# A transformer decoder stack on one core: another order of all engines, other PSUM banks, another list of covered waits

## The edit

All numbers of START and SLOTS are replaced, for every engine, so that stages, one-time work and dummy groups stand in other places of the five lists. BANKS is replaced in the same way. COVERED is made anew for the new order: it lists 144 pairs of stage and signal in place of 130, and with their ranges of tiles 2,042 waits in place of 1,800. (For some of them no wait would be issued in any case.) No stage computes anything else, and none is added or taken away. The diff, cut to its core:

```diff
--- before.py
+++ after.py
@@ -67,62 +67,62 @@
 PIECES = ("up0", "up1", "up2", "down0", "down1", "last")
 
 
-START = (0, 2310, 4622, 6939, 9254, 11568, 13881, 16193, 18513, 20823, 23137, 25450, 27763, 30077, 32387,
-         34700)
+START = (0, 2349, 4700, 7049, 9390, 11736, 14077, 16426, 18771, 21116, 23459, 25806, 28145, 30488, 32826,
+         35179)
 SLOTS = dict(
-    PE=dict(v_bias=0, turn_up0=46719, l0_project=46970, turn_up1=47483, cproj_bias=48628, x0_kv=48970,
-        l0_lat=49033, turn_up2=49231, l0_latent=49337, l0_scores=49406, warm0=49541, l0_mix0=49962,
-        l0_mix1=49974, l0_mix2=50034, l0_mix3=50047, l0_v=50248, l0_spread=50402, l0_value=50452, l0_out=50506,
-        wo_bias=50595, x0_mix=50765, turn_down1=50922, x0_turn_x=50950, x0_project=50983, turn_last=51064,
-        x0_attend=51228, f0_turn_x=51816, f0_up=51894, f0_up2=51999, warm2=52365, f0_turn_h=52561,
-        f0_turn_h2=52692, f0_down=52717, f0_down2=52719, l1_turn_x=53061, l1_project=53061, l1_scores=53178,
-        l1_mix0=53630, l1_mix2=53645, l1_mix1=53646, l1_mix3=53650, x1_keys=53691, l1_spread=53714,
-        l1_value=53754, l1_ma=53789, l1_back=53930, l1_ma_value=53970, l1_out=54202, x1_turn_x=54455,
-        x1_project=54505, x1_scores=54722, x1_values=55089, x1_mix0=55411, x1_mix1=55419, x1_mix2=55456,
-        x1_mix3=55482, x1_spread=55582, x1_value=55595, warm1=55638, x1_out=55675, x1_turn_h=56012, x1_up=56276,
-        x1_up2=56738, x1_down=56807, x1_down2=56831, f1_turn_x=58175, f1_out=58541, warm3=85795, warm10=85984,
-        warm8=86226, warm9=86436, warm4=86928, warm6=87464, warm11=87994, warm13=88007, warm12=89137,
-        warm7=90215, warm5=90664),
-    DVE=dict(quant_up0=0, columns=51, round_up0=1994, v_bias=4636, quant_up1=10992, round_up1=65248,
-        quant_up2=67188, round_up2=69169, x0_kv=70544, l0_rope=70758, cproj_bias=71147, quant_down0=71260,
...
+    PE=dict(v_bias=0, cproj_bias=45799, turn_up0=46331, l0_project=47606, x0_kv=49718, l0_lat=49815,
+        l0_latent=50062, l0_scores=50244, l0_mix0=50979, l0_mix1=50997, l0_mix2=51009, l0_mix3=51037,
+        l0_v=51199, l0_spread=51290, l0_value=51296, l0_out=51377, turn_up1=51455, x0_mix=51505, turn_up2=51577,
+        x0_turn_x=51762, turn_down1=51912, x0_project=51949, x0_attend=52016, turn_last=52216, wo_bias=52688,
+        f0_turn_x=52730, f0_up=52930, f0_up2=53022, f0_turn_h=53493, f0_turn_h2=53559, f0_down=53559,
+        f0_down2=53606, warm2=53711, l1_turn_x=53805, l1_project=53842, l1_scores=54070, warm0=54339,
+        l1_mix0=54427, l1_mix2=54440, l1_mix1=54445, l1_mix3=54449, l1_spread=54538, l1_value=54654,
+        l1_ma=54681, l1_back=54757, x1_keys=54842, l1_ma_value=54895, l1_out=55207, x1_turn_x=55446,
+        x1_project=55497, warm1=55512, x1_scores=55779, x1_values=56051, x1_mix0=56351, x1_mix2=56365,
+        x1_mix1=56371, x1_mix3=56384, x1_spread=56544, x1_value=56582, x1_out=56690, x1_turn_h=56883,
+        x1_up=57058, x1_up2=57772, x1_down=57798, x1_down2=57872, f1_turn_x=59043, f1_out=59207, warm5=87236,
+        warm7=87240, warm13=87339, warm3=87443, warm9=87698, warm8=88803, warm11=89498, warm4=89539,
+        warm10=91392, warm6=92012, warm12=95132),
+    DVE=dict(quant_up0=0, columns=2975, round_up0=7327, v_bias=8146, quant_up1=11303, cproj_bias=73575,
+        round_up1=73890, x0_kv=74585, l0_rope=74730, quant_up2=74837, l0_scores=75398, l0_peaks=75553,
+        round_up2=75562, quant_down0=75911, l0_inv=76161, quant_down1=76187, l0_back=76275, round_down0=76280,
+        l0_out=76309, round_down1=76325, x0_mix=76505, quant_last=76662, round_last=76861, x0_attend=76881,
...
-BANKS = {"p_g": 5, "p_qk0": 2, "p_qk1": 4, "p_v": 6, "l0_project.qk": 5, "l0_v.v": 6, "l0_lat.s0": 0,
-         "l0_lat.s1": 1, "l0_lat.s2": 2, "l0_lat.s3": 3, "p_vb": 5, "p_gu0": 4, "p_gu1": 2, "p_warm0": 4,
...
+BANKS = {"p_g": 7, "p_qk0": 5, "p_qk1": 6, "p_v": 5, "l0_project.qk": 5, "l0_v.v": 4, "l0_lat.s0": 0,
+         "l0_lat.s1": 1, "l0_lat.s2": 2, "l0_lat.s3": 3, "p_vb": 7, "p_gu0": 6, "p_gu1": 7, "p_warm0": 4,
...
 COVERED = {
-    ("f0_turn_h2", "dequant"): (0, 16), ("f0_turn_x", "free.xt"): (0, 3),
-    ("f0_turn_x", "l1_spread.iv"): (0, 16), ("f0_up", "free.s0"): (0, 16), ("f0_up", "x1_up.h0"): (0, 16),
-    ("f0_up2", "f0_turn_x.xt"): (0, 16), ("f1_out", "f1_turn_x.xt"): (0, 14), ("f1_out", "free.o"): (14, 16),
...
+    ("f0_turn_h2", "dequant"): (0, 16), ("f0_turn_x", "free.xt"): (0, 13), ("f0_turn_x", "x1_up.h0"): (0, 13),
+    ("f0_up", "free.s0"): (0, 16), ("f0_up", "free.s1"): (1, 16), ("f0_up", "l1_back.yb"): (0, 16),
+    ("f0_up", "l1_ma_value.y"): (0, 16), ("f0_up2", "f0_turn_x.xt"): (0, 16), ("f0_up2", "free.s3"): (0, 16),
+    ("f1_out", "f1_turn_x.xt"): (0, 14), ("f1_turn_x", "free.xt"): (14, 16), ("l0_lat", "free.s0"): (0, 16),
...
```

More of the change, by code:

```diff
@@ L67 @@
 PIECES = ("up0", "up1", "up2", "down0", "down1", "last")
-START = (0, 2310, 4622, 6939, 9254, 11568, 13881, 16193, 18513, 20823, 23137, 25450, 27763, 30077, 32387,
-         34700)
+START = (0, 2349, 4700, 7049, 9390, 11736, 14077, 16426, 18771, 21116, 23459, 25806, 28145, 30488, 32826,
+         35179)
 SLOTS = dict(
-    PE=dict(v_bias=0, turn_up0=46719, l0_project=46970, turn_up1=47483, cproj_bias=48628, x0_kv=48970,
-        l0_lat=49033, turn_up2=49231, l0_latent=49337, l0_scores=49406, warm0=49541, l0_mix0=49962,
-        l0_mix1=49974, l0_mix2=50034, l0_mix3=50047, l0_v=50248, l0_spread=50402, l0_value=50452, l0_out=50506,
-        wo_bias=50595, x0_mix=50765, turn_down1=50922, x0_turn_x=50950, x0_project=50983, turn_last=51064,
-        x0_attend=51228, f0_turn_x=51816, f0_up=51894, f0_up2=51999, warm2=52365, f0_turn_h=52561,
-        f0_turn_h2=52692, f0_down=52717, f0_down2=52719, l1_turn_x=53061, l1_project=53061, l1_scores=53178,
-        l1_mix0=53630, l1_mix2=53645, l1_mix1=53646, l1_mix3=53650, x1_keys=53691, l1_spread=53714,
-        l1_value=53754, l1_ma=53789, l1_back=53930, l1_ma_value=53970, l1_out=54202, x1_turn_x=54455,
-        x1_project=54505, x1_scores=54722, x1_values=55089, x1_mix0=55411, x1_mix1=55419, x1_mix2=55456,
-        x1_mix3=55482, x1_spread=55582, x1_value=55595, warm1=55638, x1_out=55675, x1_turn_h=56012, x1_up=56276,
-        x1_up2=56738, x1_down=56807, x1_down2=56831, f1_turn_x=58175, f1_out=58541, warm3=85795, warm10=85984,
-        warm8=86226, warm9=86436, warm4=86928, warm6=87464, warm11=87994, warm13=88007, warm12=89137,
-        warm7=90215, warm5=90664),
-    DVE=dict(quant_up0=0, columns=51, round_up0=1994, v_bias=4636, quant_up1=10992, round_up1=65248,
-        quant_up2=67188, round_up2=69169, x0_kv=70544, l0_rope=70758, cproj_bias=71147, quant_down0=71260,
[L88 to L107, removed]
-)
@@ new lines @@
+    DVE=dict(quant_up0=0, columns=2975, round_up0=7327, v_bias=8146, quant_up1=11303, cproj_bias=73575,
+        round_up1=73890, x0_kv=74585, l0_rope=74730, quant_up2=74837, l0_scores=75398, l0_peaks=75553,
+        round_up2=75562, quant_down0=75911, l0_inv=76161, quant_down1=76187, l0_back=76275, round_down0=76280,
+        l0_out=76309, round_down1=76325, x0_mix=76505, quant_last=76662, round_last=76861, x0_attend=76881,
+        x0_affine=77034, x0_norm=77121, f0_quant=77139, f0_scale=77266, f0_level=77351, wo_bias=77798,
+        x1_mask=77829, f0_gate=78005, f0_gate2=78013, h_quant=78134, h_scale=78145, h_level=78303,
+        f0_down=78591, l1_project=78894, l1_scores=78980, l1_peaks=79103, l1_inv=79378, l1_back=79481,
+        l1_below=79525, l1_ma=79530, l1_e=79578, x1_keys=79802, l1_ma_back=79805, l1_out=80217, x1_peaks=80880,
+        x1_scores=80895, x1_inv=81221, x1_back=81423, x1_out=81469, x1_affine1=81605, x1_down=83068,
+        x1_affine2=83243, x1_norm=83307, f1_quant=83325, f1_scale=83416, f1_level=83442, f1_out=84147),
@@ new lines @@
+    ACT=dict(turn_up0=0, l0_project=1626, l0_latent=3999, l0_exp1=4229, l0_exp0=4233, l0_exp2=4394,
+        l0_exp3=4503, l0_copy1=4626, l0_copy0=4630, l0_v=4682, l0_spread=4956, turn_up1=5082, l0_norm=5527,
+        turn_up2=5686, x0_turn_x=5726, turn_down1=5851, x0_project=5954, turn_last=6404, f0_turn_x=6447,
+        f0_up=6655, f0_turn_h=6992, f0_turn_h2=7020, f0_norm=7458, l1_turn_x=7479, l1_project=7940, l1_ka=7952,
+        l1_exp0=8164, l1_exp1=8328, l1_exp2=8384, l1_exp3=8475, l1_copy1=8538, l1_copy0=8563, l1_spread=8617,
+        l1_norm=9055, x1_turn_x=9277, x1_project=9300, x1_exp3=9425, x1_exp2=9492, x1_exp0=9773, x1_exp1=10062,
+        x1_values=10195, x1_copy1=10362, x1_copy0=10374, x1_spread=10412, x1_turn_h=10960, x1_up=11025,
+        x1_up2=11614, f1_turn_x=13200, f1_norm=13344),
@@ new lines @@
+    POOL=dict(l0_rope=0, l0_mix=580, l0_out=1032, x0_project=1829, x0_attend=2066, x0_affine=2116,
+        f0_level=2847, h_level=3026, f0_down=3230, l1_project=3318, l1_out=5276, x1_project=5286, x1_out=6525,
+        x1_turn_h=7609, x1_down=7762, x1_affine2=7835, f1_level=8862, f1_turn_x=8864, f1_out=9844),
```

(3 more changed lines are left out.)

## The computation

```python
x = _layernorm(x + _L0_attn_ref(x, ...))         # latent attention: q, k, v to 32 latents, rope, causal softmax
x = _layernorm(x + _L0_xattn_ref(ctx_1024, x, ...))   # linear cross attention: q @ (k^T v), layer norm with gamma, beta
x = _layernorm(x + _L0_ffn_ref(x, ...))          # fp4-quantized gate, up, silu, quantized down (704 hidden)
x = _layernorm(x + _L1_attn_ref(x, ...))         # causal softmax attention and a second, unnormalized one
x = _layernorm(x + _L1_xattn_ref(x, ctx_1024, mask, ...))  # softmax cross attention, relu layer of 1024, two norms
x = _layernorm(x + _L1_ffn_ref(x, ...))          # fp6-quantized linear layer
```

## The kernel as it stood

| | before |
|---|---|
| time, median of 3 | 974.98 us (974.42 to 976.68) |
| the profiled execution | 973.4 us, its span 971.5 us |
| PE (TensorE matmul) busy | 847.3 us, 87% |
| PEld (TensorE weight load) busy | 665.3 us, 68% |
| DVE (VectorE) busy | 766.7 us, 79% |
| ACT (ScalarE) busy | 639.1 us, 66% |
| POOL (GpSimd) busy | 303.3 us, 31% |
| chain that ended last | PE 46%, DVE 25%, ACT 20%, issue 5%, POOL 3%, DMA 1% |

### One profiled run, no edit

One profiled execution on the slowest core, in us unless ns is written; L12 is line 12 of the kernel. 1 busy time (PEld: TensorE's weight loads), 2 busy tenths in 40 slices (PEclk: granted clock), 3 DMA queues, 4 the chain that ended last, 5 costly groups with the idle time before them and its releaser, 6 DMA issues.

```text
span 971.5 us, 29766 instructions
## 1 busy us (share of the span) xinstructions
PE 847.3 (87%) x11899; PEld 665.3 (68%) x11910; DVE 766.7 (79%) x1917; ACT 639.1 (66%) x2507; POOL 303.3 (31%) x554
## 2 busy tenths in 40 slices
PE   5577789999999998999999999989999999988863
PEld 4354567776777776767777777777677776766642
DVE  6977396889888888878887888888887879787552
ACT  3245458595968677695958586777859585855541
POOL 1112122233433324232433343342324333322122
PEclk9878899999999999999999999999999999999977
DMA  9200003000000000000000000000000000000000
GB/s 334 113 6 7 9 2 102 2 27 18 15 4 24 10 25 10 7 27 18 16 19 15 10 20 7 12 22 21 12 18 16 18 11 7 8 7 6 7 2 11
DMA packets 24442, 24.88 MB, mean 26 GB/s; under 512 B 2304, under 2 KB 22640, under 8 KB 24176
## 3 DMA queue, kind: packets, MB, share of 16 engines
q1 hardware_dynamic: 24304, 22.98, 7.2%
HBM read 18.80 MB, written 2.10 MB: 22 GB/s over the span
## 4 chain that ended last, share of the span: by engine, by line
PE 46%; DVE 25%; ACT 20%; issue 5%; POOL 3%; DMA 1%; DVEq 0%; SPq 0%; POOLq 0%
PE bank L1294 23%; PE s_tile L1294 19%; ACT prob L783 10%; DVE peak L1058 7%; DVE rope_ L1050 4%; ACT k_ L816 2%; DVE stats L1000 2%; ACT q_ L816 2%; DVE y_ L1013 1%; DVE y_ L1033 1%; DVE y_ L1036 1%; ACT xt_ L722 1%; ACT k_ L877 1%; POOL rstd L650 1%; PE s_tile L1415 1%
## 5 line engine op out<-in xcount | busy, mean ns | idle before, releaser
L783 ACT ACTIVATE prob<-s_tile,low 128x128 f32<-128x128 f32 x768 | 271.6, 403 | 18.2 <-DVE low L1063 18.2
L783 ACT ACTIVATION_READ_ACCUMULATOR prob<-s_tile,low 128x1 f32 x768 | 187.4, 244 | 0.0
L1058 DVE TENSOR_REDUCE peak<-s_tile 128x4 f32<-128x512 f32 x192 | 123.3, 684 | 31.7 <-PE s_tile L1294 31.7
L648 POOL TENSOR_TENSOR var_eps<-mean_var,rsq 128x1 f32<-128x1 f32 x144 | 31.6, 219 | 350.7 <-DVE mean_var L1002 350.5
L722 ACT ACTIVATE probT<-bank 128x512 f32<-128x512 f32 x192 | 99.5, 616 | 8.9 <-PE bank L1504 8.7
L650 POOL TENSOR_TENSOR rstd<-var_eps,rsq 128x1 f32<-128x1 f32 x144 | 84.0, 583 | 11.3
L1294 PE MATMUL bank<-w_gu,xt_ 128*128 128x352 f32 x256 | 82.6, 467 | 1.8 <-DVE y_ L1013 1.0
L1504 PEld LDWEIGHTS bank<-cst,prob 32*128 32x128 f32 x3072 | 54.9, 140 | 37.2 <-issue 17.6
L1504 PE MATMUL bank<-cst,prob 32*128 32x32 f32 x3072 | 61.1, 226 | 16.6 <-ACT prob L783 10.4
L1294 PEld LDWEIGHTS bank<-w_gu,xt_ 128*128 128x128 f32 x256 | 46.8, 189 | 32.6 <-DVE y_ L1013 9.0
L764 ACT ACTIVATE rope_<-bank,colt 128x128 f32<-128x128 f32 x64 | 18.3, 368 | 73.5 <-PE bank L1294 73.5
(11 more groups left out here) (212 smaller groups left out, 2003.0 us busy)
## 6 DMA issues: line engine op xcount, KB each, us to landing
xtin<-in_xT SPq DMA_DIRECT2D x16, 128.0 KB, 2.3
next_<-in_x SPq DMA_DIRECT2D x16, 128.0 KB, 2.2
ct_<-in_ctxT SPq DMA_DIRECT2D x16, 128.0 KB, 2.3
w<-in_w SPq DMA_DIRECT2D x2, 1024.0 KB, 9.6
out<-x_ SPq DMA_DIRECT2D x16, 128.0 KB, 1.7
next_<-x_ SPq DMA_DIRECT2D x16, 127.0 KB
rowt<-in_rows SPq DMA_DIRECT2D x1, 1664.0 KB, 9.0
w<-in_gate_up SPq DMA_DIRECT2D x2, 512.0 KB, 6.2
```

Source lines behind the costliest of these rows:

```text
L783: ins = act.activation(prob[:, r, c * P:(c + 1) * P], bank[r][:, c * P:(c + 1) * P], ACT.Exp, scale=SCALES[layer], bias=low[:, b, at0:at0 ...
L1058: dve.tensor_reduce(peak[:, b, 4 * r:4 * r + 4], rows4(src[:, :]), AX_X, ALU.max)\
```

## Expected

The prediction took TensorE to bound the middle of the kernel. From 975.0 us it took 4 us for recurring stalls, 1 us for waits left out and 1 us for the fill, giving 969 us, range 959 to 981 us.

## On the chip

The edit saved 2.6% of the run time.

The kernel after takes 950.36 us (median of 4, 949.45 to 953.63); the ratio to the kernel before is 0.9743, with an interval of 0.9724 to 0.9762. The kernel before has 975.83 us with one run more (median of 4). The prediction was 969 us in a range of 959 to 981 us.

What follows compares the result with a forecast made beforehand.

Steps and rivals of the forecast that it cites:

- 242 more waits left out: Over the whole kernel: most were satisfied long before, none could be priced from the rows; 1 us taken for all.
- That TensorE bounds the middle and the work of a tile stays: Between 300 and 450 us TensorE is busy 140.41 of 150 us; the order can only touch idle time, fill and drain.
- the stalls' term: Waits recurring with each tile, 33.1 us together: a new interleaving closes a tenth to a fifth, about 4 us.
- The three waits named: TensorE's waits for the rope (13.7 us), turned inputs (11.8 us) and probabilities (7.6 us), 33.1 us together.
- The fill, 1 us: First 50 us: tile 0's rope ahead of the third up-weight piece brings scores up to 5 us sooner; counted 1 us.
- The drain: End of the kernel: named with idle time and fill as what the new order can touch; given no size.
- The way to the other side: In each tile, a dependent stage too close behind its producer adds 13.7 us: 983 us; chance of slower by over 0.2%: 0.26.

## Afterwards

### Why the prediction was wrong: the stalls that the new order fills

The main cause of the measured gain is that the new orders take idle time of TensorE out of every tile. In the middle of the span TensorE was idle for 3.23 us of each tile's 52.93 us and is now idle for 1.87 us of 51.47 us. Over ten tiles that is 13.6 of the 23.8 us by which the profiled span is shorter. Idle time of the drain gives 4.0 us, that of the fill 1.7 us, and 4.4 us are busy time of TensorE. The 256 matmuls of the gate and up products went from 82.6 to 78.4 us, while those of f1_out went from 18.1 to 19.7 us; nothing was run on why. The clock is no rival: in the middle it was granted at 1.00 both times, and its mean was 0.968 before and 0.966 after.

The new order with its banks makes the gain, and not the waits left out. With every wait issued the old order took 984.90 us and the new one 953.52 us. The prediction took 1 us for 242 more waits left out. TensorE issues only 100 fewer; about 1,090 more cost some 8 us in the old order, so that 1 us fits. What the new banks give without the new order was not run.

- **That TensorE bounds the middle and the work of a tile stays:** right. It was busy 140.41 of 150 us and is now busy 144.45; VectorE's total is 766.7 us both times.
- **The size of the stalls' term, 4 us:** this is the step that failed. The three waits named, 33.1 us over the span, were taken to be closed by a tenth to a fifth. They fell by 14.4 us: the rope's from 13.7 to 0.4 us, and that for the probabilities from 7.6 to 6.5 us (in the middle from 0.55 to 0.22 us a tile; the 6.5 us hold a single wait of 3.1 us). The third kept its 11.8 us. It was called one for turned inputs and is one for ScalarE's tanh of l1_ka, whose result is kept in the same buffer, xt_. The whole idle time of TensorE fell by 19.4 us. The profile had what was needed to expect more: such a wait is the same gap in every tile. One place in the order makes it, and one move can end it. A share of a sum of independent waits was the wrong model.
- **The fill, 1 us:** small. The first rope starts 7.6 us sooner, at 28.94 us. The stretch up to the third tile is 6.4 us shorter, but TensorE has only 1.7 us less of idle time in it. How much of this the earlier rope gives was not tried.
- **The drain:** named as open to the change and then left out of the sum, without a reason. It was worth 4.0 us of idle time.
- **The way to the other side, a new stall of every tile as large as the rope's:** it did not come with the change, though a new one of 0.39 us a tile did. The mechanism is real: with l1_ma_value one stage earlier the new kernel lost some 17 us (TensorE waited 0.85 us a tile there), and with l0_project moved back behind l1_ma some 10 us.

Why the stall could not simply be moved away is seen in the old kernel. TensorE waited there 0.96 us a tile at l1_ma, the scores of the second, unnormalized attention, until VectorE's rope of a later tile had read the same four banks. With 3 us of other matmuls put ahead of l1_ma the stall was gone and the kernel took 992.65 us against 977.34 us unchanged, since VectorE then waited 2.21 us a tile for l1_ma in place of 0.33. With one stage of 1.1 us (f1_out) put there, the kernel took 972.65 us against 976.98 us: half of the 0.96 us came back, as TensorE waited at f0_up for a copy of ScalarE. With ScalarE's f1_norm taken from ahead of that copy as well, it took 969.27 us against 977.00 us. The new orders fill both sides. Ahead of l1_ma TensorE has f1_out and l0_project of other tiles (1.13 and 1.95 us) and no longer x1_keys (1.16 us), and VectorE has f1_out and a part of f0_quant of other tiles to do until l1_ma has filled its banks.

The Trainium skill, page "Perfetto Trace Analysis", section "Optimization Strategy", says that a gap that repeats on the engine that should be saturated can mean that there isn't enough SBUF or PSUM for the next tile. The gap of 0.96 us was a wait for PSUM banks, so the trace agrees as to what was waited for; but it went away in the old kernel with the same banks, by a change of two places in the order.

The Trainium skill, page "PSUM — Partial Sum Buffer", section "PSUM bank collisions raise a hardware error", says that two engines may not use one bank in the same partitions at the same time. No run here shows a collision: each fill waits for the bank's last reader, as it must also so as not to overwrite what is still to be read. The runs show the price of such a wait: with l1_ma_value on a bank whose reader came late on VectorE, TensorE waited 2.8 us in each tile.

The two local moves in the old kernel (f1_out put ahead of l1_ma, and f1_norm later on ScalarE) give 0.84 of the 1.46 us a tile, but only 7.7 of some 25 us of the time; the drain became 2.7 us longer with them. What the rest of the distance comes from is read from the traces and was not run: the stall for the probabilities is 0.33 us a tile smaller, those for q_ and x_ (0.25 and 0.20 us) are gone, and the new one costs 0.39 us. Together that is 0.39 of the missing 0.62 us. That the fill and the drain owe their part to any one stage was not tried.

### What to carry to other kernels

Where engines run fixed lists, count the idle time of the busiest engine by tile, and split it into the gaps that each tile repeats: each is one place in the order, and is worth at most its length times the tiles. Here 0.96 us of stall filled gave 0.47 us a tile, until the place where the rest had come back was cleared too. Fill it with just the time that is missing, and look at what the engine on the other side waits for next: 1.1 us of matmuls in a gap of 0.96 us made the kernel 0.3% faster, and 3 us made it 1.6% slower. Before a stage is moved, look at who last reads the bank that it fills, and who fills it next.

### What the runs showed of the hardware

Waits that have long been satisfied cost TensorE little. 1,090 more of them made the old order 0.85% slower (0.59 to 1.11%), about 8 ns each on average, what they lengthen elsewhere included (the stall for q_ went from 0.24 to 0.51 us a tile); in the new order 1,301 more moved the ratio from 0.9743 to 0.9754, which lies within the intervals.
